# Weights lead the last tokens by eleven, landings are counted one result later, ranks and slots move forward

**Profiler page.** How to read it: one execution, slowest core, us unless ns; L and a number is a source line. 1 busy time by engine, 2 the same in 40 slices (tenths; PEclk the granted TensorE clock), 3 DMA queues, 4 the chain that set the end, 5 groups by cost and what they waited for, 6 DMA issues and landing times.

```text
span 355.0 us, 7151 instructions
## 1 busy us (share of the span) xinstructions
PE 262.4 (74%) x2028; PEld 236.1 (66%) x2028; DVE 273.6 (77%) x484; ACT 220.5 (62%) x649; POOL 166.2 (47%) x168
## 2 busy tenths in 40 slices
PE   3222932856775898899799889879999799959900
PEld 2002820944754798798699879769998799958600
DVE  2688999999999999999899899988169000039796
ACT  3433243055347859968986994994687377744791
POOL 6000005803821873784587378368657745423500
PEclk9999975695596999999999999999999899996975
DMA  6999998020147228416624731841684776895215
GB/s 222 402 422 416 414 417 371 30 70 15 37 112 204 73 79 228 127 39 155 183 70 120 192 92 48 215 127 51 166 209 152 199 198 171 206 343 203 65 59 177
DMA packets 35215, 62.86 MB, mean 177 GB/s; under 512 B 5389, under 2 KB 18911, under 8 KB 34923
## 3 DMA queue, kind: packets, MB, share of 16 engines
q1 hardware_dynamic: 29851, 52.11, 46.5%
q0 software_dynamic: 4320, 8.47, 6.8%
q10 hardware_dynamic: 1008, 1.84, 1.6%
HBM read 34.33 MB, written 28.52 MB: 177 GB/s over the span
## 4 chain that ended last, share of the span: by engine, by line
PE 39%; DVE 31%; ACT 11%; issue 8%; DMA 7%; SPq 2%; POOL 2%; ACTq 0%; POOLq 0%
PE pH L910 11%; PE pY L924 10%; DVE av L629 8%; DVE prod L593 6%; PE pO L855 5%; PE pZ L855 5%; DVE SF L595 4%; DMA yd<-fill,xg 3%; DMA xg<-xs 2%; ACT h L478 2%; PE pG L828 2%; DVE av L781 2%; ACT pair L445 1%; ACT L478 1%; ACT L445 1%
## 5 line engine op out<-in xcount | busy, mean ns | idle before, releaser
L359 POOL DMA_INDIRECT xs<-zrow,row_x x64 | 89.5, 1398 | 96.7 <-DVE zrow L660 78.1
L365 POOL DMA_INDIRECT yd<-fill,xg x71 | 71.0, 1000 | 73.6 <-ACT fill L486 34.1
L924 PE MATMUL pY<-w2T,h 128*128 x568 | 78.4, 283 | 8.4 <-ACT fill L486 5.5
L924 PEld LDWEIGHTS pY<-w2T,h 128*128 128x128 f32 x568 | 71.5, 198 | 11.1 <-issue 11.1
L478 ACT ACTIVATE h<-pH,w1b 128x128 f32<-128x128 f32 x224 | 64.5, 380 | 16.9 <-PE pH L910 16.9
L629 DVE TENSOR_TENSOR av<-pair 128x2048 f32<-128x2048 f32 x32 | 71.2, 2284 | 0.3
L910 PE MATMUL pH<-xgT,w1b 128*128 128x128 f32 x448 | 64.7, 291 | 1.9 <-issue 1.8
L910 PEld LDWEIGHTS pH<-xgT,w1b 128*128 128x128 f32 x448 | 58.2, 203 | 5.8 <-issue 5.4
L855 PE MATMUL pO<-ident,av 128*128 128x128 f32 x256 | 35.8, 301 | 8.4 <-DVE av L629 8.4
L593 DVE TENSOR_TENSOR prod<-pX,pair 128x4608 f32<-128x4608 f32 x8 | 39.6, 4948 | 2.8 <-ACT pair L431 2.8
L595 DVE TENSOR_REDUCE SF<-prod 128x576 f32<-128x4608 f32 x8 | 39.6, 4954 | 0.3
(11 more groups left out here) (154 smaller groups left out, 377.8 us busy)
## 6 DMA issues: line engine op xcount, KB each, us to landing
xs<-fill SPq DMA_DIRECT2D x21, 780.0 KB, 13.3
w1b<-in_w1s_dram SPq DMA_DIRECT2D x56, 258.0 KB, 2.9
xg<-xs SPq DMA_DIRECT2D x71, 65.0 KB, 2.4
av<-yd SPq DMA_DIRECT2D x8, 512.0 KB, 7.2
prod<-in_w1s_dram SPq DMA_DIRECT2D x8, 258.0 KB, 3.0
w2T<-in_w2t_dram SPq DMA_DIRECT2D x1, 2048.0 KB, 24.9
xall<-in_x_dram SPq DMA_DIRECT2D x1, 2048.0 KB, 28.8
out_dram<-av SPq DMA_DIRECT2D x8, 256.0 KB, 2.2
```

The costliest lines, as they stand in the source:

```text
L359: GP.indirect_dma_start(xs, index, zrow[:, c * J + j, t, :], None).then_inc(scattered[c], 16)
L365: GP.indirect_dma_start(yd, index, yb[:, n % NY, :], None, bounds_check=C * 128 * J * TOP - 1, oob_is_err=False).then_inc(y_out[n % NY], 16)
L924: PE.matmul(py, h[:, u, q], w[:, bass.ds(expert * (Q * F) + q * F, F)], start=q == 0, stop=False)
```

**Old kernel.**

| what | value |
|---|---|
| time, median of 3 (lowest to highest) | 357.35 us (355.82 to 358.47) |
| the profiled execution's own time, its span | 356.81 us, 355.0 us |
| mean granted TensorE clock | 0.905 |
| busy: TensorE, VectorE, ScalarE, GpSimd | 74%, 77%, 62%, 47% |
| VectorE in slices 4 to 28 of 40 (8.9 us each) | 80% or more in each |
| TensorE in the last 12 slices, tenths busy | 9 9 9 7 9 9 9 5 9 9 0 0 |
| chain that ended last, by engine | PE 39%, DVE 31%, ACT 11%, DMA 7% |

**Task.**

```python
out = modulated_linear(softmax(q k / sqrt(D)) v)          # 4096 tokens x 128
logits = out @ Wr.T + br
topk_vals, topk_idx = jax.lax.top_k(logits, 2)
topk_w = softmax(topk_vals)
for e in range(8):
    cw = sum(topk_w * (topk_idx == e))
    acc = acc + cw * (gelu(out @ W1[e].T + b1[e]) @ W2[e].T + b2[e])
return x + layernorm(acc + out) * ln_w + ln_b
```

**Modification.** Four edits in the order of the work; no arithmetic changes.

- `LEAD` 3 to 11: SyncE issues the weights of the first eleven late slots, instead of three, before it waits for the last chunk's scatter and loads the first late token tile; from there each token load is followed by the weights eleven slots on, until there are none left (slot 60), where before it was three slots on.
- `START` 4 to 2: every slot runs two places earlier in the program order of all engines.
- `ranks` stands behind place 2 of a stage instead of behind place 3.
- GpSimd, having issued result n, waits for the landing of result n - 2 instead of n - 1 before it adds to the count; the two left over are counted at the end.

```diff
-    LEAD, AHEAD = 3, 67
-    PLACES, START = 8, 4
+    LEAD, AHEAD = 11, 67
+    PLACES, START = 8, 2
@@ results_out (GpSimd)
-                    elif n > LATE:
-                        confirm(n - 1)
+                    elif n > LATE + 1:
+                        confirm(n - 2)
@@ end of GpSimd's program
                 places(C, 4, LAST + 1 - C * PLACES)
+                confirm(K - 2)
                 confirm(K - 1)
@@ TensorE's program, one stage
-                    places(c, 2, 4)
+                    places(c, 2, 3)
                     if c:
                         ranks(c - 1)
-                    places(c, 4, 5)
+                    places(c, 3, 5)
```

**Forecast.** Behind the attention TensorE was taken to set the time, at about 2.0 us a slot, with two holes. The terms -6.8 + 1.5 + 0.3 - 1.0 + 1.5 gave -4.5 us, so 352.9 us, between 349.6 and 356.4.

**Effect.** Run time went up by 2.1%.

The changed kernel takes 364.56 us (median of four, 362.24 to 366.67) beside 356.9 us for the kernel before in the same runs: 1.021 times as long, 95% interval 1.0135 to 1.0284. The profiled execution after took 362.24 us with a span of 360.5 us, the lowest of its four, so the trace accounts for 5.5 us of span and not for the last 2 us of the median.

What follows compares the result with a forecast made beforehand.

Steps and rivals of the forecast that it cites:

- Slots two places earlier: End of the kernel: starting slots two places earlier saves little, since the first late token tile waits for the scatter.
- The rival named beforehand: Attention stages: first token tiles late behind their scatters, six stages lose about 1.5 us each, 362.9 us; slower given 0.10.
- The hole before slot 67: Late slots: SyncE, with only tokens to issue, reaches four reads some 6 us sooner; the hole of 6.8 us goes.
- The eleven weights ahead of the scatter: Before the first late token tile: eleven weight loads standing ahead of it cost 1.5 us, a colder start 0.3.
- The wait for the first late tile: TensorE behind the attention: two slots of work moved forward turn the wait of 2.38 us into about 6.
- Earlier ranks: Attention stages: at most 0.63 us of VectorE's wait each, exponent following closely; a gain of about 1 us in all.
- The later count: End of the kernel: holds back the last chunk's read, at 330.65 us, by nearly one slot, 1.5 us.

**Why the prediction was wrong.**

The forecast was 352.9 us, between 349.6 and 356.4; the kernel took 364.56. The main cause is the two places by which the slots moved. That edit alone, on the kernel before, took 362.77 us, 1.0198 times the time before (1.015 to 1.0245), where the whole change is at 1.021; with this edit alone undone the changed kernel took 358.23 us, 1.005 times (1.0009 to 1.0092).

**Slots two places earlier.** The prediction said that this saves little at the end, and its sum put the stages that the moved slots fill at nothing, without a reason. The first was right. The second is the step that failed. In the kernel before, stages 2 and 3 had no slot at places 2 and 3; they took 28.85 and 28.86 us. With the slots there they took 31.10 and 31.17 us. On ScalarE the softmax's exponent stands behind the result of the slot at place 2; in stage 2 that result came at 85.70 us after a wait of 2.37 us for TensorE, a table load of 1.28 us followed, and the exponent ran at 87.38 us, though VectorE had written its input at 83.42 us. VectorE, which sets the length of a stage (28.3 us busy), waited 2.16 us for it in stage 2 and 2.22 us in stage 3. The Trainium skill, "PSUM — Partial Sum Buffer", section "Engine vs sequencer instructions", says that ScalarE's queue is strict FIFO; these rows agree, with the exponent's input ready 3.96 us before it ran. In the two full stages before the last the slots cost nothing (30.29 and 30.16 us, 30.16 and 30.23 before), since these had slots at all eight places already. So the loss belongs to the stages that the move filled. TensorE's clock has a part in it that no run separates: in stages 2 and 3 the granted clock was 0.67 and 0.89 and the eight matmuls of the down product ahead of the exponent took 2.07 us, against 1.06 to 1.15 us in the full stages, at 1.00, where VectorE waited only 0.31 to 0.44 us for the exponent.

Putting the exponent ahead in stages 2 and 3 of the changed kernel brought stage 2 back to 28.85 us, which shows the cause there. In stage 3 the wait for the exponent went too, but others took its place and it lasted 31.74 us; stage 4 grew to 35.00 us, and GpSimd's scatters, which stand behind the same result, came later. That kernel took 365.72 us. So the exponent is what stages 2 and 3 waited for, and freeing it does not win the time back.

**The rival named beforehand** was a loss in six stages because each first token tile comes too late, 362.9 us. The direction and nearly the size came true by another way: two stages, and the exponent. That the size agrees is luck. The rival's own mechanism stood right behind: with the exponent put ahead TensorE waited 4.17 us for the first token tile of stage 3 (0.61 in the changed kernel), and VectorE 1.19 and 1.52 us for what follows from it.

**The hole before slot 67.** TensorE idles here for the tokens of slot 67, which SyncE issues behind four reads of results. The prediction priced the hole at 6.8 us, took SyncE's issuing for its limit and expected the reads some 6 us sooner. The late slots became only 3.2 us shorter. SyncE did come to the read-back early, but the read waits for the count of landed results: 6.1 us in the changed kernel, and 5.4 us with eleven weights ahead as the only edit, where the read went out at 311.09 us against 310.55 before. In the kernel before the count was complete at 307.8 us, 2.7 us ahead of the queue, so these reads had at most 2.7 us to win from an earlier queue, and not 6. With the weights alone moved the count was complete at 311.0 us, as the late slots had started later. The hole shrank from 4.74 to 1.28 us because TensorE came to it late: the first late slot started 8.65 us later than before, the transpose behind the hole 5.7 us later (325.96 against 320.24). With the weights alone moved these were 3.5 and 0.7 us. So the hole was slack for a late start, and these reads did not go out earlier; the weights alone brought none of the 6.8 us.

**The eleven weights ahead of the scatter.** Priced at 1.8 us with the colder start; alone they moved the first late slot by 3.5 us. The scatter's landing took 4.54 us instead of 2.35, and the token tile behind it 3.13 instead of 1.90. The Trainium skill, "DMA: Bandwidth & Descriptors", section "Issuing engines are not separate DMA queues", says that transfers started by SyncE and GpSimd run on the same 16 DMA engines and interleave; this trace agrees, with GpSimd's scatter 2.2 us slower beside SyncE's weights. The hole behind took up most of this delay: alone the edit took 1.0031 times the time before (0.9995 to 1.0066).

**The wait for the first late tile** was to grow from 2.38 us to about 6; it grew to 8.02. With the slots' move alone it was 5.79. The reading that work moved forward only lengthens this wait was right.

**Earlier ranks** were to gain 1 us. Alone they changed nothing that could be measured: 0.9999 (0.995 to 1.0049). VectorE's waits moved rather than went: in the last full stage it waited 0.45 us for the copied scores and 0.63 for ranks before, and 0.74 us for the scores and 0.33 for the exponent in the changed kernel. In the trace of the changed kernel they go with a last stage 2.15 us longer at a lower clock (last section); that they cost this is not shown.

**The later count** was to cost 1.5 us at the last read. The last read went out at 331.75 us with it and at 331.76 us without it, in two kernels that have the eleven weights and the slots at place 4 and differ in the count and in ranks. No cost at that read is seen; an exact price was not measured. The first read-back of the same two kernels went out at 313.37 and 311.09 us, and their late slots started 1.2 us apart, so about 1 us there may be the later count's.

**What to carry to other kernels.**

Before moving work to an earlier free place of a woven program, read on every in-order queue what stands behind it: the place is only free if no engine on the limiting path has to pass it. A prefetch is worth what its user was waiting for, less what its transfers take from the transfer that the path waits on at that moment. When a read is late, look for the second condition that it needs: the queue that ends the wait in the trace can hide a count that would have ended it only a little earlier, 2.7 us here where 6 were counted on.

**What the hardware showed unexpectedly.**

In the last attention stage TensorE waits for a result and then runs eight down products. In the kernel before the wait is 1.19 us and they take 1.15 us. In the changed kernel the wait is 1.20 us and they take 2.07 us, at the lower clock; the timeline of the kernel before and of the changed kernel:

```profile
238.06 1.15 PE L924 MATMUL pY<-w2T,h 128*128 x8 [1.19 <-ACT fill L486]
...
243.65 2.07 PE L925 MATMUL pY<-w2T,h 128*128 x8 [1.20 <-ACT fill L487]
```

The stage's granted clock is 0.96 there and 1.00 before, and it is 2.15 us longer. The same fall stands in the profiles of the changed kernel with its slots put back and of the one with the exponent ahead (2.07 us each), and of the kernel before with ranks alone moved (1.98 us). It does not stand in those with the slots alone or the weights alone moved, which waited 1.20 us too and took 1.15 us. In the four profiles with the earlier ranks this stage takes 48.0 to 48.1 us up to the first scatter, in the three without 45.8 to 46.7. What the four have in common is the order of TensorE's work before the wait. Why it should make the clock fall stays open, and so does why ranks alone cost no time that could be measured; in that profile the hole before slot 67 was 3.43 us instead of 4.74 and so took up a part of the later start.
